# A decoder block on one core: in the local-attention layers, q, k and the probabilities are turned by VectorE and carried through DRAM scratch, and the attention matmuls use 64x32 tiles

## The edit

- q and k: VectorE turns each 128x512 rotated piece in 32x32 blocks into `qk_turned`; a transfer writes it to DRAM scratch (`park_qk`), and four transfers for each half of the heads read it back, head features on partitions (`swap`), into `qkT`. TensorE's transposes of q and k and the eight PSUM copies per step are gone, and there is one `tp` bank where there were two.
- Scores: 8 blocks of 32 queries against 96 keys, 64x32 tiles.
- Mask: 96 columns per tile, loaded from DRAM. Minimum, exponential, normalisation and the 32x32 turn of the probabilities work on 96 columns in place of 128.
- Probabilities: two transfers per unit write them to DRAM scratch by key block (`park`), four read them back (`move`).
- Values: in two halves that accumulate, on 64x32 tiles; the second copy of v is gone.
- First MLP matmul: ScalarE adds the bias of both halves and frees the bank; the DVE piece of it stays only for the final step.
- The rotation's two half-width sine products are one instruction.
- New orders for all engines.

```diff
-    MOVES = [(a, b, 0) for a, b in ((1, 0), (2, 0), (2, 1), (3, 1), (3, 2), (0, 0), (1, 1), (2, 2), (3, 3))]
-    MOVES += [(a, b, 1) for a, b in ((0, 2), (0, 3), (1, 3))]
+    NEAR = 3
+    WIDE = NEAR * BLOCK
 ORDER["tensor"]
+        ("wo", 0, -2), ("values_a", 0, -1), ("scores", 3, -1), ("values_b", 0, -1), ("project", 8, 0), ("project", 7, 0), ("project", 9, 0),
+        ("w1", 1, -3), ("w1", 2, -3), ("project", 11, 0), ("project", 10, 0), ("w1", 3, -3), ("w1", 4, -3), ("w1", 5, -3), ("values_a", 1, -1),
+        ("values_b", 1, -1), ("scores", 0, 0), ("project", 0, 1), ("project", 1, 1), ("xn", 0, -2), ("project", 2, 1), ("values_a", 2, -1),
+        ("scores", 1, 0), ("values_b", 2, -1), ("project", 3, 1), ("w2", 0, -3), ("w2", 1, -3), ("w1", 0, -2), ("project", 4, 1), ("xs", 0, 2),
+        ("project", 6, 1), ("values_a", 3, -1), ("scores", 2, 0), ("values_b", 3, -1), ("project", 5, 1),
...
-        tp = [ctx.enter_context(nc.psum_tensor(f"tp{i}", [P, 512], F32)) for i in range(2)]
+        tp = [ctx.enter_context(nc.psum_tensor(f"tp{i}", [P, 512], F32)) for i in range(TPS)]
+        sc = [ctx.enter_context(nc.psum_tensor(f"sc{i}", [P, 2, TILES, WIDE], F32)) for i in range(2)]
+        o_ps = ctx.enter_context(nc.psum_tensor("o_ps", [P, 2, 512], F32))
...
+            def park_qk(n, par, k):
+                c, t = k // TILES, k % TILES
+                sp.wait_ge(qk_32, 8 * n + 2 * (k + 1))
+                apart(sp, passed)
+                wait(sp, swapped[c], SWAPPED * n)
+                sp.dma_start(parked_qk[c, 4 * t:4 * t + 4].rearrange("a j b x -> (a j) (b x)"),
+                             qk_turned[:, t, :, :, :, :].rearrange("p b s m q -> p (b s m q)")).then_inc(qk_parked[t], 16)
+            def swap(n, par, c):
+                for t in range(TILES):
+                    sp.wait_ge(qk_parked[t], 16 * (2 * n + c + 1))
+                apart(sp, passed)
+                wait(sp, sc_full, 2 * (UNITS * (n - 1) + 2 * (c + 1)))
+                for b in range(4):
+                    sp.dma_start(qkT[b * BLOCK:(b + 1) * BLOCK, c, NEAR - 1:NEAR - 1 + BLOCKS, :, :, :].rearrange("p k s m q -> p k (s m q)"),
+                                 parked_qk[c, :, :, b, :].rearrange("k j x -> j k x")).then_inc(swapped[c], 16)
+            def park(n, par, u):
...
+                for t in range(TILES):
+                    sp.dma_start(by_key(u % 2, t), p_turned[:, u % 2, t, :, :, :].rearrange("p b h q -> p b (h q)")).then_inc(p_parked[u % 2], 16)
             def move(n, par, u):
-                for a, b, t in MOVES:
-                    sp.dma_start(pT[b * BLOCK:(b + 1) * BLOCK, u % 2, a, t:TILES, :, :],
-                                 p_turned[a * BLOCK:(a + 1) * BLOCK, u % 2, b, t:TILES, :, :]).then_inc(moved[u], 16)
+                for g in range(4):
+                    sp.dma_start(pT[g * BLOCK:(g + 1) * BLOCK, u % 2, :, g % 2:g % 2 + NEAR, :, :].rearrange("p i m h q -> p i (m h q)"),
+                                 parked_p[u % 2, spare + g:spare + BLOCKS:4].rearrange("i j x -> j i x")).then_inc(moved[u % 2], 16)
...
             def scores(n, par, u):
+                for p in range(2):
+                    for block in range(BLOCKS):
+                        t, a = block // 4, block % 4
+                        for x in range(2):
+                            head = qkT[x * DH:(x + 1) * DH, u // 2, :, :, 2 * (u % 2) + p, :]
+                            last = pe.matmul(sc[x][a * BLOCK:(a + 1) * BLOCK, p, t, :], head[:, NEAR - 1 + block, 0, :],
+                                             head[:, block:block + NEAR, 1, :], start=True, stop=True)
...
+            def half_values(par, u, pairs, first):
+                for p, b in pairs:
+                    rows = slice(b % 2 * DH, (b % 2 + 1) * DH)
+                    both = first or b < 3
...
+                    for x in range(2):
+                        h = UH * u + 2 * p + x
+                        for d in range(0, DH, BLOCK):
+                            last = pe.matmul(into[x * DH + d:x * DH + d + BLOCK, :, :], v[rows, par, b // 2, h * DH + d:h * DH + d + BLOCK],
+                                             pT[rows, u % 2, b // 2, 0:2 + 2 * both, 2 * p + x, :], start=(first and b < 2), stop=(not first and b > 1))
...
 scalar, w1
+                nc.scalar.activation(gate[gate_rows, f, :], pj[b][gate_rows, gate_cols], ACT.Identity, bias=b1[gate_rows, 1, f:f + 1]).then_inc(gated, 1)
+                nc.scalar.activation(hT[rows, f, :], pj[b][rows, 0:SEQ], ACT.Identity, bias=b1[rows, 0, f:f + 1]).then_inc(pj_taken[b], 1)
...
 vector, qk_turn
+                nc.vector.transpose(qk_turned[:, t, :, s, :, :].rearrange("p b m j -> p m b j"),
+                                    qk_rot[:, i % ROTS, :].rearrange("p (m b j) -> p m b j", m=4, b=4)).then_inc(qk_32, 1)
 vector, w1
-                nc.vector.tensor_scalar(hT[0:m, f, :], pj[b][0:m, 0:SEQ], b1[0:m, 0, f:f + 1], None, ALU.add).then_inc(pj_taken[b], 1)
```

More of the change, by code:

```diff
@@ L1415, in local_layers @@
     ORDER["tensor"] = [
[L1416 to L1419, removed]
@@ L1486, in pieces @@
             yield what, k, STEPS + 1 + ahead
-    TURNED = [event for event in pieces("tensor") if event[0] in ("xs", "qk_turn", "xn")]
+    TURNED = [event for event in pieces("tensor") if event[0] in ("xs", "xn")]
     PROJECTED = [event for event in pieces("tensor") if event[0] in ("project", "w1")]
@@ L1547, in local_layers @@
         hT = sb("hT", [P, FC, SEQ])
-        tp = [ctx.enter_context(nc.psum_tensor(f"tp{i}", [P, 512], F32)) for i in range(2)]
+        spare = NEAR - 1
+        parked_p = nc.dram_tensor("parked_p", (2, BLOCKS + spare, BLOCK, NEAR * UH * BLOCK), F32, kind="Internal").ap()
+        parked_qk = nc.dram_tensor("parked_qk", (2, BLOCKS, BLOCK, 4, 2 * 4 * BLOCK), F32, kind="Internal").ap()
+        tp = [ctx.enter_context(nc.psum_tensor(f"tp{i}", [P, 512], F32)) for i in range(TPS)]
         pj = [ctx.enter_context(nc.psum_tensor(f"pj{i}", [P, 512], F32)) for i in range(2)]
-        sc = [ctx.enter_context(nc.psum_tensor(f"sc{i}", [P, 512], F32)) for i in range(2)]
-        o_ps = ctx.enter_context(nc.psum_tensor("o_ps", [P, 2, SEQ], F32))
+        sc = [ctx.enter_context(nc.psum_tensor(f"sc{i}", [P, 2, TILES, WIDE], F32)) for i in range(2)]
+        o_ps = ctx.enter_context(nc.psum_tensor("o_ps", [P, 2, 512], F32))
         y_ps = ctx.enter_context(nc.psum_tensor("y_ps", [P, TILES, D], F32))
@@ L1561, in local_layers @@
         rope_ready = sem("rope_ready")
-        tp_full, tp_taken = sem("tp_full"), [sem("tp_taken0"), sem("tp_taken1")]
+        tp_full, tp_taken = sem("tp_full"), [sem(f"tp_taken{i}") for i in range(TPS)]
         pj_full, pj_taken = sem("pj_full"), [sem("pj_taken0"), sem("pj_taken1")]
@@ L1565, in local_layers @@
         first_squares, first_sums = sem("first_squares"), sem("first_sums")
-        rotated = sem("rotated")
-        turned_32, moved, cleared = sem("turned_32"), [sem(f"moved{u}") for u in range(UNITS)], sem("cleared")
+        rotated, qk_32, swapped = sem("rotated"), sem("qk_32"), [sem("swapped0"), sem("swapped1")]
+        p_parked, qk_parked = [sem("p_parked0"), sem("p_parked1")], [sem("qk_parked0"), sem("qk_parked1")]
+        turned_32, moved, cleared = sem("turned_32"), [sem("moved0"), sem("moved1")], sem("cleared")
         sc_full, topped, exped, summed_up, normed = sem("sc_full"), sem("topped"), sem("exped"), sem("summed_up"), sem("normed")
-        o_full, o_taken = sem("o_full"), sem("o_taken")
+        o_half, o_full, o_taken = sem("o_half"), sem("o_full"), sem("o_taken")
         wo_done, w2_done = sem("wo_done"), sem("w2_done")
@@ L1578, in local_layers, with slot @@
         stored = sem("stored")
-        def slot(table, n, what, k):
+        def slot(table, n, what, k, banks=2):
             c = table[what, k, n]
-            return c % 2, c // 2, c + 1
+            return c % banks, c // banks, c + 1
         def tp_slot(n, what, k=0):
-            return slot(TP_COUNT, n, what, k)
+            return slot(TP_COUNT, n, what, k, TPS)
         def pj_slot(n, what, k):
@@ L1695, in move @@
+            def park(n, par, u):
                 sp.wait_ge(turned_32, UNITS * n + u + 1)
                 apart(sp, passed)
-                if n == 0 and u < 2:
-                    sp.wait_ge(cleared, 1)
-                wait(sp, o_full, UNITS * n + u - 1)
-                for a, b, t in MOVES:
-                    sp.dma_start(pT[b * BLOCK:(b + 1) * BLOCK, u % 2, a, t:TILES, :, :],
-                                 p_turned[a * BLOCK:(a + 1) * BLOCK, u % 2, b, t:TILES, :, :]).then_inc(moved[u], 16)
+                sp.wait_ge(p_parked[u % 2], parked(n, u - 2))
+                wait(sp, moved[u % 2], MOVED * (2 * n + u // 2))
+                for t in range(TILES):
+                    sp.dma_start(by_key(u % 2, t), p_turned[:, u % 2, t, :, :, :].rearrange("p b h q -> p b (h q)")).then_inc(p_parked[u % 2], 16)
@@ L1704, in store, with set_spare @@
```

(95 more changed lines are left out.)

142 lines of the change are left out of this document (61 added, 81 removed).

## The computation

```python
q, k, v = jnp.split(x @ Wqkv, 3, -1)              # 256 -> 3 x 1024
q = l2norm(q) * qs; k = l2norm(k) * ksc
q = q * cos * scale + rotate_half(q) * sin * scale
k = k * cos / scale + rotate_half(k) * sin / scale
# queries in windows of 64; keys of this window and the one before
mask = (it < jb) | (it > jb + 64) | (jb == -1)
sim = jnp.where(mask, -big, einsum(q, k) * 8)
out = einsum(softmax(sim), v) @ Wo
...
xn = layernorm(x); a, gate = jnp.split(xn @ W1 + b1, 2, -1)
y = (a * gelu(gate)) @ W2 + b2
```

## Where the time went without the edit

| | before |
|---|---|
| median of 3 runs | 3710.45 us (3704.81 to 3710.89) |
| profiled execution | 3711.28 us, span 3709.7 us |
| PE busy | 3492.5 us (94%) |
| PE weight loads | 2453.3 us (66%), beside the matmuls |
| DVE busy | 2934.3 us (79%) |
| ACT busy | 2244.5 us (61%) |
| POOL busy | 2379.7 us (64%) |
| mean granted clock | 0.975 |

### One profiled run, no edit

How to read it: one execution, slowest core, us unless ns; L and a number is a source line. 1 busy time by engine, 2 the same in 40 slices (tenths; PEclk the granted TensorE clock), 3 DMA queues, 4 the chain that set the end, 5 groups by cost and what they waited for, 6 DMA issues and landing times.

```text
span 3709.7 us, 78239 instructions
## 1 busy us (share of the span) xinstructions
PE 3492.5 (94%) x25818; PEld 2453.3 (66%) x25818; DVE 2934.3 (79%) x9244; ACT 2244.5 (61%) x6802; POOL 2379.7 (64%) x2088
## 2 busy tenths in 40 slices
PE   8899999876899999999999999999999999999998
PEld 6666666544466666666666666666666666666666
DVE  4688877763988888788888888888888888888884
ACT  4455665532666666666666666666666666666663
POOL 1777776663767667667676676666766666666660
PEclk9799999887999999999999999999999999999999
DMA  4767776784011121111211111111111112121111
GB/s 130 181 192 190 187 189 181 172 189 119 19 34 31 28 69 40 51 33 30 64 41 53 34 50 41 56 41 31 56 37 58 40 28 67 29 58 38 27 35 46
DMA packets 223105, 277.92 MB, mean 75 GB/s; under 512 B 60624, under 2 KB 184048, under 8 KB 221168
## 3 DMA queue, kind: packets, MB, share of 16 engines
q0 software_dynamic: 40960, 134.25, 14.7%
q1 hardware_dynamic: 181600, 138.54, 13.1%
q10 hardware_dynamic: 144, 0.13, 0.0%
HBM read 192.00 MB, written 2.10 MB: 52 GB/s over the span
## 4 chain that ended last, share of the span: by engine, by line
PE 62%; DVE 8%; SPq 2%; issue 1%; POOL 1%; DMA 1%; ACT 0%; DVEq 0%; POOLq 0%; ACTq 0%
PE pj L1857 26%; PE y_ps L1912 9%; PE pj L1929 8%; PE y_ps L1938 7%; PE sc L1885 5%; PE o_ps L1902 4%; PE tp L1865 3%; DVE l_probs L2150 3%; SPq L1701 2%; DVE l_qk_cos L2112 2%; PE tp L1835 1%; DVE l_qT L2046 1%; DVE l_ss L2105 1%; DVE l_hT L2187 0%; DVE l_qk_sin L2114 0%
## 5 line engine op out<-in xcount | busy, mean ns | idle before, releaser
L1857 PE MATMUL pj<-w_qkv,l_xT 128*128 128x512 f32 x2304 | 1082.5, 603 | 48.3 <-DVE l_hT L2187 36.5
L1798 POOL TENSOR_TENSOR l_qk_rot<-l_qk_cos,l_qk_sin 128x512 f32<-128x512 f32 x376 | 580.1, 1543 | 688.3 <-DVE l_qk_sin L2115 565.9
L1857 PEld LDWEIGHTS pj<-w_qkv,l_xT 128*128 128x128 f32 x2304 | 408.5, 191 | 435.7 <-issue 376.6
L511 POOL DMA_INDIRECT f_rows<-in_emb,f_expert x512 | 505.4, 987 | 226.4 <-issue 144.9
L2001 ACT ACTIVATE l_probs<-l_probs,l_low 128x128 f32<-128x128 f32 x1536 | 595.0, 397 | 3.5 <-DVE l_low L2150 2.9
L1929 PE MATMUL pj<-l_xnT,l_w 128*128 128x256 f32 x2112 | 481.9, 380 | 1.2 <-issue 1.2
L1966 ACT ACTIVATE l_qk_raw<-pj 128x512 f32<-128x512 f32 x384 | 228.6, 595 | 398.6 <-DVE l_qk_sin L2115 276.1
L2150 DVE CUSTOM_DVE_ANT_0 l_probs<-sc,l_shut,l_r_q 128x128 f32<-128x128 f32 x1536 | 434.9, 339 | 29.7 <-PE sc L1885 29.0
L1929 PEld LDWEIGHTS pj<-l_xnT,l_w 128*128 128x128 f32 x2112 | 391.6, 191 | 50.6 <-issue 1.8
L1803 POOL TENSOR_TENSOR l_r_q<-l_ssm,l_minus_half 128x8 f32<-128x8 f32 x188 | 370.7, 1972 | 15.7
L2112 DVE TENSOR_TENSOR l_qk_cos<-l_qk_raw,l_rope 128x512 f32<-128x512 f32 x384 | 345.8, 900 | 0.0
(11 more groups left out here) (339 smaller groups left out, 6792.2 us busy)
## 6 DMA issues: line engine op xcount, KB each, us to landing
l_pT<-l_p_turned SPq DMA_DIRECT2D x1728, 32.0 KB, 1.8
w_qkv<-in_L_ffn_Wqkv SPq DMA_DIRECT2D x12, 1024.0 KB, 7.5
l_pT<-l_p_turned SPq DMA_DIRECT2D x576, 16.0 KB, 1.8
l_w<-in_ff_w SPq DMA_DIRECT2D x6, 1408.0 KB, 6.5
f_rows<-in_emb,f_expert POOLq DMA_INDIRECT x512
w_o<-in_L_ffn_Wo SPq DMA_DIRECT2D x6, 1024.0 KB, 5.5
w_qkv<-in_L_ffn_Wqkv SPq DMA_DIRECT2D x12, 512.0 KB, 4.9
l_xf<-l_stream SPq DMA_DIRECT2D x48, 128.0 KB, 2.3
```

Source lines behind the costliest of these rows:

```text
L511: pool.indirect_dma_start(rows[:, j % RH, k, :], None, dram["emb"], bass.IndirectOffsetOnAxis(ap=expert[:, n % 2, at:at + 1], axis=0)).the ...
L1798: pool.tensor_tensor(qk_rot[:, i % ROTS, :], qk_cos[:, b, :], qk_sin[:, b, :], ALU.add).then_inc(rotated if s == 0 else pool_front, 1)
L1857: last = pe.matmul(pj[b][:, :], xT[:, k, t * P:(t + 1) * P], w_qkv[:, k, s * INNER + c * 512:s * INNER + (c + 1) * 512], start=(k == 0), s ...
```

## A guess before measuring

The prediction took TensorE to bound the local layers: 3.5 + 0.4 + 0.8 - 0.6 = 4.1 us a step, times 48 about 197 us off 3710, so 3515 us, range 3430 to 3620.

## Measured

New time over old: 0.9386, so faster.

The changed kernel takes 3481.49 us (median of 4 runs, 3472.29 to 3489.28) against 3710.03 us: ratio 0.9386, 95% interval 0.9361 to 0.9411, 228.5 us less. The forecast was 3515 us.

The account below looks back on a forecast made before the run.

Parts of the forecast that it names:

- TensorE bounds the local layers: Local layers, 1300 to 3600 us: TensorE busy 2257 of 2300 us, so its time per step, 48 times, sets the gain.
- The transposes: TensorE's eight turns of q and k per step, 0.44 us each: removing them saves 3.5 us a step.
- The wait for the bank that VectorE frees: Projection's wait for the bank VectorE frees last: most of it goes as ScalarE frees the bank, 0.8 us a step.
- The small matmuls: Scores and values on TensorE: 0.85 to 0.95 us a scores unit, 1.05 a values unit, 0.4 us a step gained.
- 0.2 us over its arithmetic: Scores and values units: the 0.2 us that today's units lie above the computed sum, added to the new units too.
- The other side: Rival: small tiles don't run eight at a time, 32 ns a record, about 3890 us; slower given chance 0.10.
- the forecast's own 0.08 us: Small matmuls on TensorE: 96 columns cost some 0.08 us a record, scaled from the projection's 0.43 us for 512 columns.
- VectorE some 4 us a step lighter and off the bound: VectorE gives up four copies and six bias adds, gains eight turns: some 4 us a step lighter, off the bound.
- The allowance of 0.6 us a step for new waits: Waits that the DRAM round trips or the single transpose bank may bring: 0.6 us a step taken off the gain.

## Review

### Why the prediction was right, and where its terms missed

- **TensorE bounds the local layers: right, and the main cause.** The changed kernel took 228.5 us less because TensorE's part of a step shrank: an undisturbed step went from 57.0 to 51.5 us, 3.5 by the transposes of q and k that are gone, 1.4 by two waits of the projection, 0.7 by shorter scores and values. With the eight groups of four transposes put back on TensorE as pure load, the changed kernel took 3611.2 us, 3.4% or 117 us more, and a step 54.9 us: 3.4 of the 5.5 us. With most of VectorE's load put back instead (4.0 of 5.1 us a step), the undisturbed step stayed at 51.5 us. The new orders were not tried alone. The three parts add up to 5.6 us and leave them nothing of their own, but the 1.4 and the 0.7 may rest on them in part.
- **The transposes, forecast at 3.5 us a step (eight of 0.44 us): right.** 3.4 us came back when they did. Leaving out three in four of them in the old kernel gave 2.0 us of 2.6, because the projection's waits for its banks grew from 36.5 to 51.4 + 18.0 = 69.4 us: their worth depends on the rest of the change.
- **The wait for the bank that VectorE frees, forecast at 0.8 us a step: under-sized.** Moving that bias add to ScalarE alone, in the old kernel, gave 62 us (3661.5 us, ratio 0.9832) and 1.4 us a step. The forecast took the idle time before the instruction (0.81 us) as the cost. From start to start the place cost 1.07 us. A second wait of 0.30 us was not in the forecast, and the idle column showed none of it: the projection waited for a bank that ScalarE freed late because ScalarE waited for VectorE's rotation. ScalarE's wait for it fell from 255.3 us to 0.4 once VectorE had no bias adds.
- **The small matmuls, forecast at 0.4 us a step gained: 0.7, by another mechanism in part.** Values came to 1.03 us a unit in three units of four and 1.23 in the fourth (1.05 forecast), scores to 0.79 and, in the fourth, 0.97 (0.85 to 0.95 forecast). The error was to charge every group 0.2 us over its arithmetic. The trace has this only where the next group has another tile shape: the same scores took 0.79 us ahead of values on their own shape, 0.97 ahead of a projection. With scores on 64x64 tiles between values on 64x32 a unit took 2.21 us, with values on 64x64 around scores on 64x32 2.11, with one shape 1.82. Ahead of a projection, scores took 1.04 us on 64x64 tiles and 0.97 on 64x32, so the smaller tiles as such gave 0.07 us.
- **The other side, 32 ns a record and 3890 us: wrong.** 64 records of scores pass in 0.79 us, 12 ns each. By the forecast's own 0.08 us for the 96 columns of a record they would take 5.1 us one by one and 1.3 four at a time, so more than four run at once. The Trainium skill ("TensorE: Matmul & The Clock Gate", Part 3) says that tiles of the array work at the same time, each adding about 4 ns of issue. By that 64 records could be issued in an estimated 0.26 us. The trace agrees in that the number of records costs little: with the values on 64x64 tiles, half as many records for the same columns, the two halves together took 1.34 us, where they had taken 1.23.
- **VectorE some 4 us a step lighter and off the bound: right.** Its busy time in an undisturbed step fell from 47.6 to 42.5 us (a third of 142.9 and 127.6), 5.1 less. It was not wholly off the bound before: the 0.30 us above came by way of it.
- **The allowance of 0.6 us a step for new waits: near in size by luck, wrong in kind.** It was meant for the trips through DRAM and the single transpose bank. Between first and last residual add the changed kernel has no wait for a transfer, where the old one had 20.6 us. New are 27.4 us, 0.6 a step, in which TensorE stops with nothing to wait for that the profile names; most of these stops are waits for instructions, as the last section shows.

Together the forecast said 4.1 us a step, and 4.9 came (231.4 us over 47 steps): the bank waits and the small matmuls were each too small, by 0.6 and 0.3 us.

### What to carry to other kernels

Where one engine is busy 98% of a stage, price a change by that engine's start-to-start times, waits included: the idle column hides part of each short wait and all of some. Put small-tile matmuls of one shape side by side. Where a pair of groups depends on each other, another group between them may pay: the two halves of the values took 1.23 us together and 0.46 + 0.57 apart, though no run tried that alone. And removing work from the bound is worth its full price only if the banks it waits for come free as much earlier.

### What the runs showed of the hardware that was not expected

- Changing tile shape between neighbouring groups goes with about 0.3 us of TensorE's time a unit (two changes): 2.11 us in place of 1.82 with values on 64x64 tiles, and 2.21 with scores on 64x64, of which the larger scores explain 0.07. Within the changed kernel alone, scores took 0.79 us ahead of values of their shape and 0.97 ahead of a projection. Which part of it is the load of weights wasn't tried.
- TensorE stops inside dense runs of small matmuls, mostly in the middle of a group, with no semaphore pending. Three of the stops in the changed kernel, with the idle time before the instruction:

```profile
1456.74 0.31 PE L1906 MATMUL o_ps<-l_pT,l_v 64*32 64x64 f32 x7 [1.48 <-issue]
...
1824.98 0.42 PE L1906 MATMUL o_ps<-l_pT,l_v 64*32 64x64 f32 x3 [4.58 <-issue]
...
2193.22 1.55 PE L1875 MATMUL pj<-w_qkv,l_xT 128*128 128x512 f32 x3 [1.44 <-issue]
```

  They return at the same places every 363 to 371 us, seven steps. Between first and last residual add 5.7 us of them are left, of 27.4, with transposes put back ahead of the projections, 0.6 with half as many matmuls in the scores, and none with half as many in the values. The transfers that the trace calls instruction traffic settle what they wait for. One queue moves a 16 KB packet for every 256 of TensorE's instructions, all kinds counted, in each run (303 packets in the changed kernel, 255 with half as many values or scores matmuls, 209 before). Each of the 18 stops in the changed kernel before 3400 us ends 1.2 to 1.6 us after such a packet has ended, though only 4% of all moments of that stretch lie so soon after one and no sooner; so do the 8 stops before 3500 us with the transposes as load and the 16 before 3430 us with VectorE's load put back. (Two stops near the end, of 0.6 and 2.8 us in the changed kernel, end far from any packet and are of another kind; the 0.6 us left above are one of these.) At the longest stop TensorE ran dry at 1820.40 us, the packet went from 1822.25 to 1823.52, and the matmuls went on at 1824.98. So TensorE waited for its instructions. Why these packets came late isn't shown; the DMA engines were as busy (0.60) with the values on 64x64 tiles, where no stop is left. The Trainium skill ("Runtime: NRT & Kernel Launch", Instruction fetch mechanics) says that instructions come in blocks by the sequencer's own DMA queue, mostly hidden. The trace agrees with the blocks; here up to 4.58 us at a time was not hidden.
